# Attention on one core: weighing steps issued in pairs, the last four weights summed as two pairs, the normalisation on ScalarE, v tiles in pairs

**Trace summary.** The page is one execution under the profiler, slowest core; times in us unless marked ns, Lnnn a source line. Parts: engine busy times, 40 slices in busy tenths (PEclk is TensorE's granted clock), DMA queues, the critical chain, the costliest instruction groups (busy, mean ns, idle before and its releaser), DMA issues. The chain is left out here.

```text
span 4823.5 us, 75128 instructions
## 1 busy us (share of the span) xinstructions
PE 4039.1 (84%) x18884; PEld 1759.9 (36%) x18884; DVE 3302.4 (68%) x6622; ACT 2404.1 (50%) x4452; POOL 3493.8 (72%) x1785
## 2 busy tenths in 40 slices
PE   1899899898989989899859988688787878888787
PEld 0222222222222222222248744344443444444344
DVE  5776676666767667676412381388888888888887
ACT  0465565565566556566613353144444444444444
POOL 1588888888988888898933211277877777778776
PEclk9899999999999999999979999899999999999999
DMA  4111111111111111111078788599999999999998
GB/s 173 47 51 41 43 51 38 46 53 39 51 45 38 45 52 49 42 44 45 17 293 304 274 320 214 185 388 379 362 372 365 382 360 384 382 369 365 370 381 335
DMA packets 301211, 939.78 MB, mean 195 GB/s; under 512 B 40736, under 2 KB 74144, under 8 KB 290512
## 3 DMA queue, kind: packets, MB, share of 16 engines
q0 software_dynamic: 165888, 604.05, 32.6%
q1 hardware_dynamic: 133840, 330.43, 20.4%
q10 hardware_dynamic: 1152, 1.57, 0.1%
HBM read 780.62 MB, written 104.43 MB: 183 GB/s over the span
## 5 line engine op out<-in xcount | busy, mean ns | idle before, releaser
L548 DVE TENSOR_REDUCE nmx<-mring 128x1 f32<-128x512 f32 x2048 | 1297.5, 679 | 685.2 <-PE mring L653 685.0
L1354 POOL DMA_INDIRECT gat<-gather_table,idc x1152 | 1348.5, 1171 | 545.9 <-issue 463.5
L505 ACT ACTIVATE pr<-ering 128x512 f32<-128x512 f32 x2048 | 1149.9, 597 | 887.5 <-PE ering L673 879.4
L1470 PE MATMUL pac<-smt,wds 128*128 128x512 f32 x2304 | 1099.5, 622 | 25.7 <-ACT smt L1369 25.7
L673 PE MATMUL ering<-qs,ks 98*128 98x512 f16 x2048 | 783.8, 392 | 92.7 <-ACT pr L505 48.5
L653 PE MATMUL mring<-ks,qs 96*128 96x512 f16 x2048 | 788.3, 393 | 36.8 <-DVE nmx L548 25.8
L1369 ACT COPY smt<-ptr 128x512 f32<-128x512 f32 x576 | 335.3, 582 | 794.3 <-PE ptr L1482 794.1
L1422 DVE SCALAR_TENSOR_TENSOR pbb<-gat,wtc,pa 128x256 f32<-128x256 f32 x1152 | 513.7, 480 | 265.4 <-ACT pa L1379 251.7
L1482 PE MATMUL ptr<-cst,sm 128*128 128x128 f32 x2304 | 371.9, 287 | 325.2 <-DVE sm L1436 324.7
L398 POOL TENSOR_TENSOR psum<-pr 128x2048 f32<-128x2048 f32 x128 | 580.0, 4531 | 61.8 <-ACT pr L505 61.8
L1470 PEld LDWEIGHTS pac<-smt,wds 128*128 128x128 f32 x2304 | 438.4, 201 | 487.8 <-issue 448.6
(11 more groups left out here) (127 smaller groups left out, 3032.3 us busy)
## 6 DMA issues: line engine op xcount, KB each, us to landing
toep<-toe SPq DMA_DIRECT2D x32, 2048.0 KB, 7.9
gather_table<-pix SPq DMA_DIRECT2D x64, 512.0 KB, 8.3
va<-v_pixel_major SPq DMA_DIRECT2D x40, 512.0 KB, 14.0
gat<-gather_table,idc POOLq DMA_INDIRECT x1152, 6.3
xs<-xa SPq DMA_DIRECT2D x16, 1024.0 KB, 4.8
xin<-xa SPq DMA_DIRECT2D x16, 1024.0 KB, 5.5
v_pixel_major<-vt SPq DMA_DIRECT2D x32, 512.0 KB, 3.3
attn_out<-yo SPq DMA_DIRECT2D x64, 256.0 KB, 2.4
```

What stands on the lines that cost most here:

```text
L505: act.activation(pr[:, step % NT, n % HQ, :], ering[n % 2][:, :], ACT.Exp).then_inc(s_e, 1)
L548: dve.tensor_reduce(nmx[:, g, n // CH, n % CH:n % CH + 1], mring[n % 3][:, :], AX.X, ALU.max, negate=True).then_inc(s_mf, 1)
L1354: gp.indirect_dma_start(gat[:, r, :, :].rearrange("p q c -> p (q c)"), None, tab, bass.IndirectOffsetOnAxis(ap=idc[:, e, u:u + 1], axis=0) ...
L1470: mm = pe.matmul(pac[e][o][:, :], wds[:, k, tap, o * P:(o + 1) * P], smt[:, tap % 3, k, :], start=tap == 0 and k == 0, stop=tap == TAPS - ...
```

**Starting point.**

| | before |
|---|---|
| time, median of 3 runs | 4829.72 us (4816.64 to 4844.78) |
| span of the profiled execution | 4823.5 us |
| TensorE busy, 400 to 2200 us | about 90% |
| busy in the whole span: TensorE, VectorE, ScalarE, GpSimd | 4039.1, 3302.4, 2404.1, 3493.8 us |
| attention stage | about 185 to 2390 us |

**Reference program.**

```python
# x: (4, 256, 64, 64); 16 areas of 1024 pixels; 8 heads of 32 channels
x = x + attention(_gn(x), ...)
qkv = _bn(_conv(x, qkv_w), qkv_g, qkv_b, qkv_m, qkv_v)
q, k, v = (qkv[:, :, :HEAD_DIM], qkv[:, :, HEAD_DIM:2 * HEAD_DIM], qkv[:, :, 2 * HEAD_DIM:])
attn = jnp.einsum('bhdn,bhdm->bhnm', q, k) * scale
attn = jax.nn.softmax(attn, axis=-1)
out = jnp.einsum('bhdm,bhnm->bhdn', v, attn)
...
x = x + deformable_conv(_gn(x), ...)
```

**Patch.** TensorE issues two weighing steps behind each other in every fourth slot, and the denominators behind them. GpSimd sums the last four weight tiles of a half as two pairs, so there are five sums instead of four and 11 additions instead of 12. The normalisation of the next area's x goes from GpSimd (two instructions) to ScalarE (four). v tiles are made and evacuated in pairs, q and k tiles have other slots, the maxima end two slots earlier (M_END), and their transposition stays in slot 28.

```diff
             QKN = 2 * CH
+            NXN = CH * KC
...
-            V_AT = (1, NT + 1)
-            QK_TILES = tuple(range(NT + 2, NT + 9, 2))
-            QK_SLOTS = tuple(n + 1 for n in QK_TILES)
-            M_END = NT * HQ - 4
+            NV = NT // 2
+            V_SLOT = (2, 4, 6, 8)
+            QK_SLOT = ((11, 14, 16, 18), (3, 7, 11, 15))
+            NORM_SLOT = (9, 9, 10, 10)
+            M_END = NT * HQ - 6
+            T_SLOT = M_END + 2
...
+            SUMS = ((0, 4), (4, 4), (8, 4), (12, 2), (14, 2))
...
+            DEN_AT = (13, 21, 29, SLOTS + 1, SLOTS + 5)
+            NUM_SLOT = (18, 2)
+            DEN_SLOT = (22, 6)
...
+                    def add(i, g, k, x):
...
+                        first, n = SUMS[k]
...
+                        total = psum[:, q % 2, :, :].rearrange("p h n -> p (h n)")
+                        part = [pr[:, (first + y) % NT, :, :].rearrange("p h n -> p (h n)") for y in range(n)]
+                        gp.wait_ge(s_e, i * (HG * EXN) + (E0 + g * EXN + (first + x + 1) * HQ))
...
+                        gp.tensor_tensor(total, part[0] if x == 1 else total, part[x], ALU.add).then_inc(s_add, 1)
...
-                            for k in range(QUADS):
-                                add_quad(i, g, k)
-                                if k == 0 and g == 0 and not last:
-                                    gp.wait_ge(s_v, i * NT + NT)
-                                    gp.sem_inc(s_gate, 1)
-                                    normalise(i + 1)
-                                if k == Y_SUM[1] and not (first and g == 0):
-                                    divide(*before)
-                                if k == Y_SUM[0]:
-                                    divide(i, g, 0)
-                                if not last and k == QL_SUM:
-                                    for t in range(2):
-                                        split(i + 1, g, t)
-                    normalise(0)
+                            for x in range(1, 4):
+                                add(i, g, 0, x)
+                            if not (first and g == 0):
+                                divide(*before)
+                            for x in range(1, 4):
+                                add(i, g, 1, x)
+                            if not last:
+                                split(i + 1, g, 0)
+                            add(i, g, 2, 1)
+                            if not last:
+                                split(i + 1, g, 1)
+                            for x in range(2, 4):
+                                add(i, g, 2, x)
+                            divide(i, g, 0)
+                            for k in (3, 4):
+                                add(i, g, k, 1)
...
+                    def scales(j):
...
+                        act.copy(cur[:, :], src.rearrange("p a s -> p (a s)")).then_inc(s_cur, 1)
...
+                    def normalise(j, n):
...
+                        c, k = n // KC, n % KC
...
+                        sl = slice(c * 512, (c + 1) * 512)
+                        act.activation(xn[:, k, sl], xin[:, k, sl], ACT.Identity, bias=cur[:, 2 * k + 1:2 * k + 2],
+                                       scale=cur[:, 2 * k:2 * k + 1]).then_inc(s_xn, 1)
...
+                                if g == 0 and not last:
+                                    if slot == 0:
+                                        scales(i + 1)
+                                    for n in range(NXN):
+                                        if slot == NORM_SLOT[n]:
+                                            normalise(i + 1, n)
...
+                                if g == 0 and slot in V_SLOT:
+                                    t = V_SLOT.index(slot)
...
+                                    dve.tensor_tensor(
+                                        vt[:, :, 2 * t:2 * t + 2, :],
+                                        wbank[:, :].rearrange("p (t g c) -> p g t c", t=2, g=HG),
+                                        vsh[:, :].rearrange("p (g c) -> p g c", g=HG).unsqueeze(2).broadcast_to(
+                                            [P, HG, 2, P]), ALU.add).then_inc(s_ve, 1)
...
                                     if slot == M_END - 1:
                                         max_all(i + g, 1 - g)
-                                    if slot == M_END + 1:
+                                    if slot == T_SLOT + 1:
                                         max_parts(i + g, 1 - g)
...
-                        if g == 0 and n == 0:
-                            pe.wait_ge(s_xn, j + 1)
+                        if g == 0 and t == 0:
+                            pe.wait_ge(s_xn, j * NXN + (c + 1) * KC)
...
+                    def v_pair(i, t):
...
+                        for u in range(2):
+                            at = (2 * t + u) * P
+                            for k in range(KC):
+                                mm = pe.matmul(wbank[:, u * C:(u + 1) * C], xn[:, k, at:at + P], wvs[:, k, :],
+                                               start=k == 0, stop=k == KC - 1)
                         mm.then_inc(s_v, 1)
...
+                        q = g * NS + k
+                        c = 0 if k < CHUNK_SUMS[0] else 1
+                        opens, closes = k in (0, CHUNK_SUMS[0]), k + 1 in CHUNK_SUMS
...
+                            mm = pe.matmul(den[HD * h:HD * h + HD, :], ones[:, :], psum[:, q % 2, h, :],
+                                           start=opens, stop=closes, tile_position=(0, HD * h))
...
                                 pair(0)
-                                if g == 0:
-                                    for t in share(slot, *V_AT, NT):
-                                        v_tile(i, t)
-                                if (slot - DEN_AT) % 8 == 0:
-                                    k = (slot - DEN_AT) // 8
-                                    if k >= 0:
-                                        denominators(i, g, k)
-                                    elif not (first and g == 0):
-                                        denominators(*before, k + QUADS)
+                                if g == 0 and slot in V_SLOT:
+                                    v_pair(i, V_SLOT.index(slot))
                                 pair(1)
-                                if not last and slot in QK_TILES:
-                                    qk_tile(i + 1, g, QK_TILES.index(slot))
-                                if slot % 2:
-                                    if slot > 1:
-                                        weigh(i, g, slot // 2 - 1)
-                                    elif not (first and g == 0):
-                                        weigh(*before, STEPS - 1)
+                                if not last and slot in QK_SLOT[g]:
+                                    qk_tile(i + 1, g, QK_SLOT[g].index(slot))
+                                if slot % 4 == 1:
+                                    for step in (slot // 2 - 2, slot // 2 - 1):
+                                        if step >= 0:
+                                            weigh(i, g, step)
+                                        elif not (first and g == 0):
+                                            weigh(*before, STEPS + step)
+                                if slot in DEN_AT:
+                                    denominators(i, g, DEN_AT.index(slot))
+                                if slot + SLOTS in DEN_AT and not (first and g == 0):
+                                    denominators(*before, DEN_AT.index(slot + SLOTS))
                                 for n in units[2:]:
                                     max_unit(i + g, odd if g == 0 else 1 - odd, 1 - g, n)
-                                if slot == M_END and not (g and last):
+                                if slot == T_SLOT and not (g and last):
                                     max_transpose(i + g, 1 - g, last)
```

More of the change, by code:

```diff
@@ L236, in build @@
             s_w = sem("s_w")
-            s_ready, s_ksz = sem("s_setup_done"), sem("s_shift_rows")
+            s_ones, s_ready, s_ksz = sem("s_ones"), sem("s_setup_done"), sem("s_shift_rows")
             s_xin, s_cur, s_xn = sem("s_xin"), sem("s_cur"), sem("s_xn")
@@ L251, in build @@
             s_pn, s_dv = sem("s_pool_norm"), sem("s_dve_chain2")
-            s_pa, s_p3 = sem("s_pair_added"), sem("s_third_added")
+            s_add = sem("s_added")
             s_den, s_dn, s_rc = sem("s_den"), sem("s_den_copied"), sem("s_recip")
@@ L256, in build @@
             QKN = 2 * CH
+            NXN = CH * KC
             MXN = HQ * NT * CH
             EXN = NT * HQ * CH
-            V_AT = (1, NT + 1)
-            QK_TILES = tuple(range(NT + 2, NT + 9, 2))
-            QK_SLOTS = tuple(n + 1 for n in QK_TILES)
-            M_END = NT * HQ - 4
+            NV = NT // 2
[4 more added lines that the diff above has]
+            T_SLOT = M_END + 2
             SLOTS = NT * HQ
             STEPS = NT * CH
```

(113 more changed lines are left out.)

4 lines of the change are left out of this document (removed).

**Forecast.** TensorE was taken to set the pace in the attention stage. Savings of 44 + 42 + 30 + 28 = 144 us, less 65 us taken back, gave 4750 us, between 4690 and 4825.

**Outcome.** The edit hardly moved the run time (+0.38%).

| | before | after |
|---|---|---|
| time, median of 11 runs each | 4829.72 us (4816.64 to 4844.78) | 4848.52 us (4835.51 to 4871.05) |
| ratio to before, 95% interval | | 1.0038 (1.0021 to 1.0054) |
| span of the profiled execution | 4823.5 us | 4846.7 us |
| first to last weighing matmul | 167.2 to 2415.3 us | 173.6 to 2431.5 us |
| GpSimd busy, 200 to 2400 us | 1926.2 us | 1739.5 us |

The kernel became 0.4% slower, where about 1.65% faster was forecast. The attention stage, from the start of the first to the start of the last weighing matmul, takes 2257.9 us instead of 2248.1. So of the 23.2 us between the two profiled executions 9.8 lie in the stage, 6.4 ahead of it and 7.0 behind it. The part behind it took 2405.7 to 2421.5 us in the profiles of all the runs shown here, so a few microseconds there say nothing of the change.

What follows compares the result with a forecast made beforehand.

Steps and rivals of the forecast that it cites:

- The 28 us net for the pairs: TensorE, attention stage: about 60 us saved in changes of shape over 32 half areas, less 32 us for the fifth sum.
- a fifth sum at 32 us: TensorE, each half area: the added sum costs 1.0 us a half, 32 us in all.
- the 65 us taken back: Attention stage: 65 us deducted for normalisation between exponentials, 2 us weighing blocks, and six slots without maxima instead of four.
- 44 + 42 + 30 = 116 us: TensorE: waits for GpSimd's normalisation 44, transposition's waits for VectorE 42, half rate after the first kind of wait 30.
- 79 us that were forecast: Whole kernel: the gain left from 144 us of savings after 65 us were deducted.
- The wait for GpSimd's normalisation: TensorE's product of the next area's q and k waits 15 times, 44.2 us; most of it should go.
- the transposition's wait for VectorE: TensorE's transposition of the maxima waits 31 times, 42.3 us; most should go with the last maxima two slots earlier.
- The feared cost of six slots without maxima: Attention stage: TensorE waits for exponentials in six maxima-free slots instead of four; part of 65 us deducted, not sized alone.
- The 30 us for the clock: TensorE runs at half its rate after waits for GpSimd's normalisation; 2 us saved each time, 30 us.
- The rival: VectorE's maxima in 26 slots hold TensorE back 6 us a half, 190 us lost, 4875 us; chance of slower 0.12.

**Why the prediction was wrong.**

**The main cause.** The waits that the change was counted on to remove are gone, and issuing the weighing steps in pairs cost more than it saved. The changed kernel takes 1.0038 of the time of the kernel before; with single steps put back, and nothing else, it takes 0.9974 (4807.38 us). So the pairs cost about 31 us, where they were counted as a gain. Pairs put alone into the kernel before make it 1.0118, about 57 us slower. In the changed kernel nearly all of the loss sits at the end of each half, where hardly any maxima stand between the score tiles: with single steps there only, and pairs everywhere else, it takes 0.9980 (4810.49 us). And there it is the clock, which has two levels in these traces: TensorE stood at the lower one for 113 us between the first and the last weighing matmul, and for 48 us with single steps at the end of the halves, while its direct waits for exponentials stayed as they were (103.0 and 107.8 us).

**The 28 us net for the pairs: right, and too small.** The prediction counted what pairs, and sums put behind them, save on TensorE, some 60 us in changes of shape, and a fifth sum at 32 us against it. The saving is real: two steps hold TensorE 1.86 us, start to start, with a maximum's matmul or a score tile behind them, where two single steps hold it 2.00 us and change shape once more. The Trainium skill, page TensorEngine Tiling (Array Packing), section Key Properties, says that a change of tiling mode drains TensorE; the 0.09 us by which a weighing step starts later than a score tile and the saving in a pair agree with it in direction. I estimate 0.14 + 0.09 = 0.23 us a pair from these times, 59 us for the kernel's 256 pairs; the prediction had 8 x 0.15 us a half for them, 38 us.

**The step that failed: the 65 us taken back.** For what the change would newly make TensorE wait, the prediction took back 65 us, and it named three causes: a pair in one piece, six slots without maxima, ScalarE's new work. So the causes were half seen, but the sum was far too small. An estimate from the traces shows it. It sets the time from each start on TensorE to the next against about the shortest that the same two instructions take at the full clock, over all runs: the latter, added up, is TensorE's own work, and the rest are delays.

| us, first to last weighing matmul | before | changed | single steps at the ends of halves | single steps everywhere |
|---|---|---|---|---|
| stretch | 2248.1 | 2257.9 | 2225.7 | 2228.9 |
| own work | 1881 | 1819 | 1834 | 1882 |
| delays at the full clock | 246 | 356 | 343 | 304 |
| delays at the lower clock | 120 | 82 | 50 | 43 |

TensorE's own work fell by 62 us, more than the 28 that were forecast. But 44 + 42 + 30 = 116 us of delays were to go and 65 to come, and in fact the delays rose by 72 us, from 366 to 438: some 188 us came in place of 65. About half of them, 438 - 347 = 91 us, are the pairs': 52 at the full clock and 39 at the lower one. That is against 63 us of own work saved, and settles most of how their 31 us arise. Direct waits show little of it, since a delay is in no wait while the matmul ahead still counts as busy: those for exponentials rose from 46.0 to 103.0 us and those for maxima from 23.6 to 42.6 us, and with single steps they are 87.5 and 46.7 us.

The clock's part is seen in the pairs themselves. The stretches of the changed kernel around the slow pair at 1082 us (us, busy time and count of each engine, then the granted clock, DMA share and GB/s):

```profile
1078.00:1082.00 4.00, 3.09 (x10) 0.68 (x7) 3.14 (x6) 3.52 (x7) 3.98 (x2) 0.88 0.44 111
1082.10:1085.00 2.90, 2.90 (x17) 0.72 (x20) 0.00 (x0) 0.72 (x2) 2.90 (x2) 0.59 0.27 98
```

Between 200 and 2400 us, 15 pairs right behind a transposition of the maxima took 2.79 to 3.27 us instead of 1.74; at about 1.25 us each that is some 19 us. With single steps in these slots there were none.

What the prediction did not count is that a single weighing step is also work that TensorE does while ScalarE catches up. ScalarE takes 0.54 us for an exponential (eight in 4.33 us), TensorE 0.22 us for a score tile, and there are two score banks. With single steps there are four score tiles between two weighing steps, with pairs eight. This reason fits the delays at the full clock; it is argued from these numbers, and no run shows it by itself.

**ScalarE's pace has a part in it.** With half of each exponential left out, the changed kernel takes 4726.93 us and the kernel before 4795.91 us: the change then wins 69 us. That this is close to the 79 us that were forecast for the full kernel is partly luck. With the exponentials cut, no pair behind a transposition runs at the lower clock, but the kernel before also loses to GpSimd: its denominators wait 41.9 us for GpSimd's sums instead of 9.5, which the changed kernel, with fewer additions, does not.

**What was right.** The wait for GpSimd's normalisation (44.2 us) and the transposition's wait for VectorE (42.3 us) are gone. The earlier maxima look worth more than was counted: with them spread over 28 slots again the changed kernel takes 4898.98 us, 1.0163 of the kernel before, about 60 us more, and its transposition waits 62.8 us. But in that run all 31 pairs behind a transposition were slow, so this was measured beside the pairs and was not tried with single steps. The feared cost of six slots without maxima is smaller than that gain, even with the pairs in them.

**The 30 us for the clock: won, and lost again.** TensorE stood at the lower level for 143 us between the first and the last weighing matmul of the kernel before, for 44 us with single steps and for 113 us with the pairs. It was busy for 109, 29 and 98 us of that, and a matmul takes twice as long there (0.43 us from start to start instead of 0.22), so I estimate half of it as lost: 54, 15 and 49 us. So the clock gave back some 40 us without the pairs, and 5 with them.

**The rival did not come true.** VectorE, with 64 maxima of 678 ns in 26 slots, was to hold TensorE back 6 us a half, 190 us in all. The direct waits of the maxima for it rose by 19 us, and all delays ahead of a maximum's matmul behind a score tile by some 40 us, by the estimate above.

**What stays open.** Even with single steps the kernel is only 12 us faster than before, though 86 us of waits are gone. Its waits for exponentials (87.5 us) and for maxima (46.7 us) are 65 us longer than before. Which of the six slots without maxima, the denser maxima and ScalarE's new work brings these is open: none was put back with single steps, and the normalisation on ScalarE and the v pairs were not run by themselves. The fifth sum, forecast at 32 us, adds 5 to 20 us, by a run with four sums and single steps at 4801.96 us. What brings the clock down at the end of a half is open too: with single steps there the waits are as long and the clock stays up.

**What to carry to other kernels.**

An engine that sets the pace still needs work to do while its partner empties a short ring: before grouping instructions to save a change of shape, look at which long instruction fills the gap behind which short ones, and group only where other work stands between. Even there it gained nothing here: with the pairs kept only where maxima stand between the score tiles the kernel takes 0.9980 of the kernel before, with none 0.9974. All eight banks are in use here (two for scores, three for maxima, one each for products, weighed v and denominators; the Trainium skill, page PSUM — Partial Sum Buffer, section Specifications (TRN2), gives eight per partition), so a third score bank would have to be taken from something else. When several small changes are bundled, put each back by itself: here one part was worth 60 us, beside the others, and another cost 31. And look at the granted clock as well as at the waits: here the waits stayed and the clock made the difference.

**What the runs showed of the hardware.**

The lower clock can meet the longest work. In the changed kernel TensorE was busy 3.09 of 4.00 us ahead of the pair at 1082 us, and the granted clock of that stretch was 0.88 and of the next 0.59, so that 1.74 us of work took 2.90. The busy share ahead of it does not tell when: with single steps in that place TensorE was busy 3.73 of 4.76 us, nearly the same share, and the granted clock was 1.00. The Trainium skill, page TensorE: Matmul & The Clock Gate, section What's actually happening, names two states of the clock, 1.2 and 2.4 GHz. The rows agree: a maximum's matmul of the kernel before starts 0.43 us ahead of the next at the lower level and 0.22 us at the upper one, and 0.59 is a mean over a stretch that mixes both.

```profile
803.28 0.39 PE L653 MATMUL mring<-ks,qs 96*128 96x512 f16 x1
803.50 0.38 PE L673 MATMUL ering<-qs,ks 98*128 98x512 f16 x1
...
899.03 0.63 PE L653 MATMUL mring<-ks,qs 96*128 96x512 f16 x1
899.46 0.63 PE L673 MATMUL ering<-qs,ks 98*128 98x512 f16 x1
```
